# Two copies of the queries and an unrolled loop in place of one copy and a saved part, in a fused fp32 decoder

## The chip, the cores and the metric

The kernel runs on one core of one Trainium2 chip. Times are device microseconds (us) of one execution. TensorE (PE in the profile, PEld for its weight loads) multiplies matrices into PSUM, VectorE is DVE, ScalarE is ACT, GpSimd is POOL, and SyncE (SP) issues most of the transfers.

## The reference

Two decoder layers in fp32 on 32 sequences of 100 tokens with 256 features, each with self attention, cross attention to 361 context rows and a mixture of experts. The change touches the cross attention of layer 0 alone:

```python
x = x + _L0_xattn_ref(_layernorm(x, axis=-1), ctx_512, L0_xattn_Wq, L0_xattn_Wkv, L0_xattn_Wo)

def _L0_xattn_ref(x, z, Wq, Wkv, Wo):      # x (32, 100, 256), z (32, 361, 128)
    NUM_HEADS, HEAD_DIM = 16, 16
    SCALE = HEAD_DIM ** (-0.5)
    Q = (x @ Wq.T).reshape(B, xN, NUM_HEADS, HEAD_DIM)
    KV = (z @ Wkv.T).reshape(B, zN, 2, NUM_HEADS, HEAD_DIM)
    K, V = KV[:, :, 0], KV[:, :, 1]
    attn = jnp.einsum('bqhd,bkhd->bhqk', Q, K) * SCALE
    attn = jax.nn.softmax(attn, axis=-1)
    O = jnp.einsum('bhqk,bkhd->bqhd', attn, V).reshape(B, xN, DIM)
    return O @ Wo.T
```

## The kernel before

`tiled_cross_attention` (L1400) works in 16 turns of two sequences each (`TURNS = B // 2`). The heads of a turn make eight groups of four heads (`GROUPS = 8`): two sequences, two tiles `t` of 128 rows of the turned queries, and within a tile the even and the odd heads (`r`, `PAR = 2`). Each engine runs its own program over the turns, written as a turn ahead (`turn(-1, ...)`), a hardware loop `Fori` over the turns 0 to 14, and a last turn 15. The engines meet at semaphores alone.

A turn has eight steps n = 0 to 7. In each step four things are done for four different groups, so that a group travels through the steps (`SCORED, SHIFTED, TURNED, WEIGHED = 6, 4, 3, 2`):

- `scores` (L1557): PE multiplies the queries `qT` by the keys `kT`, four heads into two halves `s..0` and `s..1`; DVE takes the negated maxima of each half (`maxima`, L1771, the reduce is L1775).
- `turn_maxima` and `shift`, in even steps: PE turns the maxima of two groups, DVE adds them to the queries and writes `qS`.
- `turned_scores` (L1583, the matmul is L1594): PE makes the scores again with keys on the partitions and the maximum already taken off, into `p..0` and `p..1`; ACT takes the exponents of each half (`exponents`, L1720, the instruction is L1724).
- `weigh` (L1600, the matmul is L1613): PE multiplies the exponents by the values; ACT moves the sums out.

Between these stand the pieces of the turn (`PIECES`): projections for the next turn (`xT`, `q`, the keys `k..`, the values `v..`) and the output of this one (`r`, `t`, `y`). On PE the order within a step is scores, pieces, turned maxima in even steps, turned scores, weigh.

PSUM has eight banks. Six of them form three pairs, 0 to 2, which the halves `s` and `p` take in turn (`Pairs`, L201): a half occupies a pair until DVE or ACT has read it. The list of pairs is written out in L1454 to L1456. Steps 0 to 6 take the pairs n, n+1, n+2, n+3 modulo 3 for s0, s1, p0, p1; step 7 takes 7, 8, 7, 8 modulo 3, which is 1, 2, 1, 2. The step 0 that follows takes 0, 1, 2, 0. Ahead of any matmul of `scores` or `turned_scores`, PE waits for both of its halves' pairs:

```python
for half in range(2):
    sr.wait_free(pe, f"s{g}{half}", i)
```

ACT moves the new queries into `qT` in step 1 (`move_queries`, L1711). The group that is shifted in step 2 still belongs to the turn whose queries are then overwritten, so DVE copies its part into `kept` in step 0 (L1835), and ACT waits for that copy (`queries_kept`).

ACT and DVE of the turn ahead also issue or await the start of other work: ACT issues one 1,408 KB load of expert weights (`c_wgu`) per step in turn -1.

Of the kernel before, what the change touches and what calls it, by code (L numbers as in the profile page):

```python
# [200 lines left out]
class Pairs(Ring):  # L201
# [8 lines left out]

    def plan(self, names, pairs):
        self.bank = {name: pair % self.n for name, pair in zip(names, pairs)}
        self.order = {name: sum(self.bank[m] == self.bank[name] for m in names[:n]) for n, name in enumerate(names)}
        self.per = [sum(self.bank[m] == b for m in names) for b in range(self.n)]
        assert len(self.bank) == len(names) == len(pairs)
        self.base = [self.uses[self.first + 2 * b] for b in range(self.n)]
        return self
# [1182 lines left out]
def tiled_cross_attention(k, tiled, ahead_to, ahead_from, ahead_loaded):  # L1400
# [12 lines left out]
    GROUPS = 2 * G  # L1413
# [9 lines left out]
    with ExitStack() as ctx:  # L1423
# [10 lines left out]
        xT = sb("xT", [128, KC, 2, S])  # L1434
        qT = sb("qT", [128, T, PAR, 2 * S])
        kept = sb("kept", [128, PAR, S])
        kT = sb("kT", [128, 2, T, KEYS * CH])
# [8 lines left out]
        loaded, ctx_loaded = tiled.loaded, tiled.ctx_loaded  # L1446
        prepared, marks_made, queries_kept = sem("prepared"), sem("marks_made"), sem("queries_kept")
        passed, norm_step, den_ready = sem("passed"), sem("norm_step"), sem("den_ready")
        keys_marked = sem("keys_marked")

        def group(n, by):
            return (n + by) % GROUPS

        sr = Pairs(k, 0, 3).plan([f"{a}{group(n, by)}{half}" for n in range(GROUPS)  # L1454
                                  for a, by in (("s", SCORED), ("p", TURNED)) for half in range(2)],
                                 [n + x for n in range(GROUPS) for x in ((0, 1, 2, 3) if n < GROUPS - 1 else (0, 1, 0, 1))])  # L1456
        sr.ends(TURNS, [f"{a}{group(n, by)}{half}" for n in range(GROUPS)
# [12 lines left out]
        def back(n, by, i):  # L1470

            return i if n >= by else i - 1

        with nc.Block() as block:
# [19 lines left out]
            @block.gpsimd  # L1494
            def _(pool):
                layer_norm_rstd(pool, ln, 0)
                pool.memset(nmx[:], 0.0).then_inc(prepared, 1)
                pool.wait_ge(ln.xn_ready, 2)
                pool.memset(v[:], 0.0).then_inc(passed, 1)
                pool.wait_ge(passed, 1)  # L1500
                pool.memset(v[:, :, :, :, A:A + 1], 1.0).then_inc(prepared, 1)
                pool.wait_ge(marks_made, 2 + PAR)

                def mark_keys(m, i):
                    u, t = int(m[1]), int(m[2])
                    mr.wait_moved(pool, i, m)
                    pool.sem_inc(passed, 1)
                    for r in range(PAR):
                        pool.tensor_scalar(kM[:, u, t, r, :], kT[:, u, t, :], unmarked[:, r:r + 1], mark[:, r:r + 1],  # L1509
                                           ALU.mult, ALU.add).then_inc(keys_marked, 1)  # L1510

                def turn(i):
                    mark_keys("k00", i)
                    layer_norm_rstd(pool, ln, i + 2)
                    for m in KEY_PIECES[1:]:
                        mark_keys(m, i)

                turn(-1)
                with pool.Fori(0, TURNS - 1) as i:
                    turn(i)  # L1520

            @block.tensor
            def _(pe):
# [32 lines left out]

                def scores(n, i):  # L1557
                    g = group(n, SCORED)
                    u, tile, r = g // G, g % G // PAR, g % PAR
                    of = i if n + SCORED >= GROUPS else i - 1  # L1560
                    if g == 0:
                        mr.wait_moved(pe, of, "q")
                    if r == 0:
                        mr.wait_moved(pe, of, f"k{u}{tile}")
                    for half in range(2):
                        sr.wait_free(pe, f"s{g}{half}", i)
                    for a in range(TILES_R):
                        rows = slice(32 * a, 32 * a + 32)
                        last = pe.matmul(sr.one(f"s{g}{a // 2}", a % 2, S, CTX),  # L1569
                                         qT[rows, tile, r, u * S:(u + 1) * S],  # L1570
                                         kT[rows, u, tile, 0:CTX], start=True, stop=True)
                        if a % 2:
                            sr.fill_done(last, f"s{g}{a // 2}")
# [82 lines left out]

                def turn(i, this, nxt):
                    for n in range(GROUPS):
                        if ahead(n, SCORED, this, nxt):
                            scores(n, i)  # L1660
                        elif not this:
                            sr.pass_over_in(pe, i, *[f"s{group(n, SCORED)}{half}" for half in range(2)])
# [20 lines left out]
                pe.wait_ge(prepared, PREPARED)  # L1683
                turn(-1, False, True)
                with pe.Fori(0, TURNS - 1) as i:
                    turn(i, True, True)
                turn(TURNS - 1, True, False)

            @block.scalar
            def _(act):  # L1690
# [19 lines left out]

                def move_queries(i):  # L1711
                    if not isinstance(i, int) or i >= 0:
                        act.wait_ge(queries_kept, i + 1)
                    mr.wait_full(act, "q", i)
                    for r in range(PAR):
                        last = act.activation(qT[:, :, r, :], mr.at("q", 128, T, 2 * S), ACT.Copy,
                                              scale=parity[:, r:r + 1])
                    mr.move_done(last, "q")
# [11 lines left out]

                def piece(m, i):
                    if m == "xT":
                        move(mr, "xT", i, xT[:], mr.at("xT", 128, KC, 2, S))
                    elif m == "q":
                        move_queries(i)
                    elif m[0] == "k":
# [5 lines left out]

                def turn(i, this, nxt):
                    for n in range(GROUPS):
                        for m in PIECES[n]:
                            if this if m in OWN else nxt:
                                piece(m, i)
                        if ahead(n, TURNED, this, nxt):
                            exponents(n, i)
                        if ahead(n, WEIGHED, this, nxt):  # L1750
                            move_sums(n, i)
                        if not this:
                            load_ahead(n)

                act.wait_ge(marks_made, 1 + PAR)
                act.wait_ge(prepared, PREPARED)
                turn(-1, False, True)
                with act.Fori(0, TURNS - 1) as i:
                    turn(i, True, True)
                turn(TURNS - 1, True, False)  # L1760

            @block.vector
            def _(dve):
# [14 lines left out]

                def shift(n, i):
                    g = group(n, SHIFTED)  # L1780
                    u, tile = g // G, g % G // PAR
                    of = kept if g == GROUPS - PAR else qT[:, tile, :, u * S:(u + 1) * S]
                    mr.wait_full(dve, f"w{g}", i)
                    for r in range(PAR):
                        last = dve.scalar_tensor_tensor(qS[:, g // PAR % 2, r, :], mr.at(f"w{g}", 128, S),
                                                        mark[:, r:r + 1],
                                                        of[:, r, :],
                                                        ALU.mult, ALU.add)
# [30 lines left out]

                def turn(i, this, nxt):  # L1820
                    for n in range(GROUPS):
# [10 lines left out]
                        if n % PAR == 0 and ahead(n, SHIFTED, this, nxt):  # L1832
                            shift(n, i)
                        if this and n == 0:
                            dve.tensor_copy(kept[:], qT[:, T - 1, :, S:2 * S]).then_inc(queries_kept, 1)  # L1835
                        if nxt and n == 1:
# [5 lines left out]
                dve.tensor_reduce(parity[:], k.quarter_rows[:].rearrange("p (a r) -> p r a", r=PAR), AX.X, ALU.add)\  # L1842
                   .then_inc(marks_made, 1)
                statistics(0)
                apply(0)
                for r in range(PAR):
                    dve.tensor_reduce(mark[:, r:r + 1], k.ident[:].rearrange("p (a n) -> p n a", n=32)[:, 16 * (1 - r), :],
                                      AX.X, ALU.add).then_inc(marks_made, 1)
                dve.wait_ge(marks_made, 1 + PAR)
                dve.tensor_scalar(unmarked[:], mark[:], -1.0, 1.0, ALU.mult, ALU.add).then_inc(marks_made, 1)  # L1850
                dve.wait_ge(prepared, PREPARED)
                turn(-1, False, True)
                with dve.Fori(0, TURNS - 1) as i:
                    turn(i, True, True)
                turn(TURNS - 1, True, False)
        sr.done(TURNS)
# [1493 lines left out]
```

## Time and profile before

| | |
|---|---|
| median of 3 runs | 3380.69 us (3375.73, 3380.69, 3385.89) |
| profiled execution | 3375.73 us, span 3373.9 us |
| mean granted TensorE clock | 0.979 |
| busy over the span | PE 94%, PEld 70%, DVE 52%, ACT 45%, POOL 26% |
| the stage of the change | about 600 to 1136 us of the span |

The profile is of the fastest of the three runs. A share of busy time is an average over all stages. PE and PEld overlap, and ends of matmuls are modelled, so the start of one group of matmuls against the start of the next is the better measure of what PE spends. "Idle before" names what ended the idle time of an engine ahead of an instruction; "issue" means that nothing that the profile shows was waited for.

### The profile page before, as it was taken

The numbers are of one execution on the slowest core, as the hardware profiler recorded it, in microseconds if no ns is written. First come the engines' busy times: TensorE is split into PE (matmuls) and PEld (weight loads), VectorE is DVE, ScalarE is ACT, GpSimd is POOL, SyncE is SP. The second block draws the span as 40 slices with busy tenths as digits, with TensorE's granted clock in tenths as the row PEclk, the third lists the DMA queues.
The fourth block names the chain that finished last, engine by engine and source line by source line (L and its number), as shares of the span: only waits on it lengthen the run. The fifth ranks groups of instructions, "written<-read, shape, count | busy, mean of one in ns | idle before, by whom it ended". The sixth has DMA issues, their size and how long they took to land. (4 is left out here: it accounts for less than half of the span.)

```text
span 3373.9 us, 77810 instructions
## 1 busy us (share of the span) xinstructions
PE 3179.8 (94%) x26274; PEld 2353.6 (70%) x26275; DVE 1771.0 (52%) x4700; ACT 1516.6 (45%) x4278; POOL 869.3 (26%) x982
## 2 busy tenths in 40 slices
PE   8999999799999898999998989999999999998992
PEld 6777777466666666777776767777777777766871
DVE  4655555466666554222224655666666666663433
ACT  4555555355555321222222336666666666642220
POOL 1000000111111101333332110223323323346874
PEclk9999999899999899999999999999999999999996
DMA  8600000300000232111113000110000000125784
GB/s 263 185 0 0 0 0 0 145 13 11 11 13 9 91 104 78 32 29 32 29 23 94 0 0 8 35 29 20 19 11 12 17 10 12 29 72 145 210 223 135
DMA packets 136409, 181.31 MB, mean 54 GB/s; under 512 B 36157, under 2 KB 108602, under 8 KB 135309
## 3 DMA queue, kind: packets, MB, share of 16 engines
q1 hardware_dynamic: 84112, 133.96, 12.8%
q0 software_dynamic: 45760, 26.67, 4.9%
q10 hardware_dynamic: 6460, 19.66, 1.6%
q8 instruction: 49, 0.80, 0.1%
q14 instruction: 28, 0.22, 0.0%
HBM read 116.11 MB, written 103.61 MB: 65 GB/s over the span
## 5 line engine op out<-in xcount | busy, mean ns | idle before, releaser
L1309 DVE TENSOR_REDUCE e_nmx<-PS 128x1 f32<-128x361 f32 x416 | 221.4, 532 | 337.8 <-PE PS L1156 331.8
L931 POOL DMA_INDIRECT slot_rows<-r_row,r_rows_now x256 | 256.6, 1002 | 336.8 <-DVE e_p L1316 290.2
L1156 PE MATMUL PS<-e_cT,e_qT 128*128 128x361 f32 x832 | 332.2, 481 | 0.0
L1775 DVE TENSOR_REDUCE b_nmx<-PS 100x2 f32<-100x722 f32 x256 | 225.0, 906 | 178.5 <-PE PS L1569 178.5
L1261 ACT ACTIVATE e_pT<-PS 121x384 f32<-121x384 f32 (+1 forms) x416 | 199.4, 480 | 219.8 <-PE PS L1163 219.7
L2706 PE MATMUL PS<-c_wgu,c_tile_xT 128*128 x912 | 290.9, 462 | 7.4 <-issue 6.5
L1163 PEld LDWEIGHTS PS<-ident,e_p 128*121 128x121 f32 x1248 | 197.9, 184 | 96.2 <-ACT e_pT L1261 0.4
L1266 ACT ACTIVATE e_p<-PS,e_nmx 128x361 f32<-128x361 f32 x416 | 232.8, 560 | 35.7 <-DVE e_nmx L1309 35.6
L2706 PEld LDWEIGHTS PS<-c_wgu,c_tile_xT 128*128 128x128 f32 x912 | 169.8, 191 | 84.1 <-issue 9.4
L1156 PEld LDWEIGHTS PS<-e_cT,e_qT 128*128 128x128 f32 x832 | 145.3, 190 | 114.4 <-issue 107.7
L2970 POOL DMA_INDIRECT sum<-f_y,f_y_token x128 | 199.5, 1559 | 66.6 <-issue 54.6
L1724 ACT ACTIVATE b_pT<-PS 121x600 f32<-121x600 f32 x256 | 157.7, 668 | 111.7 <-PE PS L1594 111.7
L1163 PE MATMUL PS<-ident,e_p 128*121 128x128 f32 x1248 | 204.0, 273 | 0.3 <-ACT e_pT L1261 0.3
L1145 PE MATMUL PS<-e_wv,e_cT 128*121 128x512 f32 x384 | 196.5, 593 | 1.6 <-PEq L198 1.6
L557 ACT ACTIVATE a_sm<-a_sm,a_nmx 100x100 f32<-100x100 f32 x512 | 186.1, 369 | 13.8 <-DVE a_nmx L629 13.8
L1316 DVE TENSOR_SCALAR e_p<-e_p,e_rden 128x361 f32<-128x361 f32 x416 | 181.6, 437 | 14.8
L1509 POOL TENSOR_SCALAR b_kM<-b_kT,b_unmarked,b_mark 128x363 f32<-128x363 f32 x128 | 85.9, 681 | 348.1 <-ACT b_kT L1696 344.5
L2769 ACT ACTIVATE c_gated<-PS 128x352 f32<-128x352 f32 x114 | 53.0, 465 | 240.0 <-PE PS L2706 240.0
L2726 PE MATMUL PS<-c_wd,c_hT 128*128 x684 | 157.2, 379 | 0.7 <-DVE c_hT L2795 0.7
L1177 PE MATMUL PS<-e_pT,e_v 121*64 121x100 f32 x3072 | 146.0, 251 | 0.4 <-ACT e_pT L1261 0.4
L263 POOL TENSOR_TENSOR a_rstd<-a_var,minus_half 100x2 f32<-100x2 f32 x17 | 12.0, 705 | 515.6 <-DVE a_var L308 515.6
L1177 PEld LDWEIGHTS PS<-e_pT,e_v 121*64 121x64 f32 x3072 | 133.5, 137 | 8.4 <-ACT e_pT L1261 0.6
(347 smaller groups left out, 6516.2 us busy)
## 6 DMA issues: line engine op xcount, KB each, us to landing
f_w<-in_f_W SPq DMA_DIRECT2D x64, 384.0 KB, 3.5
slot_rows<-a_empty SPq DMA_DIRECT2D x1, 21504.0 KB, 65.3
f_xg<-slot_rows SPq DMA_DIRECT2D x64, 336.0 KB, 4.0
c_wgu<-in_c_GU ACTq DMA_DIRECT2D x8, 1408.0 KB, 7.3
sum<-X SPq DMA_DIRECT2D x2, 3200.0 KB, 57.2
f_sums<-sum SPq DMA_DIRECT2D x16, 400.0 KB
b_cT<-in_ctx_T SPq DMA_DIRECT2D x32, 181.5 KB, 2.3
e_cT<-in_ctx_T SPq DMA_DIRECT2D x32, 181.5 KB
```

The costliest lines, as they stand in the source:

```text
L557: act.activation(sm[:, h % 2, r, x, :], sm[:, h % 2, r, x, :], ACT.Exp, bias=nmx[:, h, r, x:x + 1], accum_out=den[:, h, r, x:x + 1]).then_ ...
L931: pool.indirect_dma_start(out=self.rows, in_=self.row[:, u, :], in_offset=None, out_offset=bass.IndirectOffsetOnAxis(ap=self.rows_now[:, u ...
L1145: mr.fill_done(pe.matmul(mr.at(v_name, KEYS, 512), cT[:, u, c * KEYS:(c + 1) * KEYS], wv[:, n * 512:(n + 1) * 512], start=True, stop=True) ...
L1156: sr.fill_done(pe.matmul(sr.at(f"s{m}", ROWS, CTX), qT[:, at:at + ROWS], cT[:, u, 0:CTX], start=True, stop=True), f"s{m}")
L1163: last = pe.transpose(tr.at(f"p{m}", KEYS, CH, ROWS)[:, c, :], p[:, m % NP, c * KEYS:(c + 1) * KEYS], k.ident[:])
L1177: last = pe.matmul(ob.at(o, 128, 4, S)[r * A:(r + 1) * A, j, :], v[:, u, c, h, :], pT[:, c, h * S:(h + 1) * S], start=(c == 0), stop=(c == ...
L1261: tr.move_done(act.activation(pT[:, :, at:at + rows], tr.at(f"p{m}", KEYS, CH, ROWS)[:, :, 0:rows], ACT.Copy), f"p{m}")
L1266: sr.move_done(act.activation(p[:, m % NP, 0:CTX], sr.at(f"s{m}", ROWS, CTX), ACT.Exp, bias=nmx[:, m:m + 1], accum_out=den[:, m:m + 1]), f ...
L1309: dve.tensor_reduce(nmx[:, m:m + 1], sr.at(f"s{m}", ROWS, CTX), AX.X, ALU.max, negate=True).then_inc(max_ready, 1)
L1775: sr.move_done(dve.tensor_reduce(nmx[:, g // PAR % 2, 2 * half:2 * half + 2, 16 * (1 - r)], sr.both(f"s{g}{half}", S, CTX), AX.X, ALU.max, ...
L2706: last = pe.matmul(banks.at(f"{a}{n}", 128, HALF), xT[:, c, :], wgu[:, bass.ds(now, 1), what, c, n * HALF:(n + 1) * HALF] .rearrange("p o ...
L2970: pool.indirect_dma_start(out=k.sums[n % 2].rearrange("s b d -> (s b) d"), in_=y[:, n % 4, half, :], in_offset=None, out_offset=bass.Indir ...
```

## The change

The queries get two copies, `qT[:, 0]` and `qT[:, 1]`, one for even turns and one for odd ones. The copy into `kept` and the wait for it go. Since which copy is meant has to be fixed in the code, the loop of PE, ACT and DVE is unrolled by two: `Fori` now runs 7 times over a body of two turns (0 to 13), and turns 14 and 15 are written out behind it. The written-out list of pairs goes as well: the 32 halves of a turn take the pairs in plain rotation, so step 7 takes 1, 2, 0, 1. Steps 0 to 6 keep their pairs. ACT starts after one mark (`parity`) instead of three.

```diff
@@ class Pairs
-    def plan(self, names, pairs):
-        self.bank = {name: pair % self.n for name, pair in zip(names, pairs)}
-        self.order = {name: sum(self.bank[m] == self.bank[name] for m in names[:n]) for n, name in enumerate(names)}
-        self.per = [sum(self.bank[m] == b for m in names) for b in range(self.n)]
+    def plan(self, names):
+        self.bank = {name: n % self.n for n, name in enumerate(names)}
+        self.order = {name: n // self.n for n, name in enumerate(names)}
+        self.per = [len(range(b, len(names), self.n)) for b in range(self.n)]
@@ tiled_cross_attention
-        qT = sb("qT", [128, T, PAR, 2 * S])
-        kept = sb("kept", [128, PAR, S])
+        qT = sb("qT", [128, 2, T, PAR, 2 * S])
...
-                                  for a, by in (("s", SCORED), ("p", TURNED)) for half in range(2)],
-                                 [n + x for n in range(GROUPS) for x in ((0, 1, 2, 3) if n < GROUPS - 1 else (0, 1, 0, 1))])
+                                  for a, by in (("s", SCORED), ("p", TURNED)) for half in range(2)])
...
+        def buffer(n, by, par):
+
+            return par if n + by < GROUPS else 1 - par
@@ PE
-                                         qT[rows, tile, r, u * S:(u + 1) * S],
+                                         qT[rows, buffer(n, SCORED, par), tile, r, u * S:(u + 1) * S],
...
-                turn(-1, False, True)
-                with pe.Fori(0, TURNS - 1) as i:
-                    turn(i, True, True)
-                turn(TURNS - 1, True, False)
+                turn(-1, 1, False, True)
+                with pe.Fori(0, (TURNS - 1) // 2) as m:
+                    for par in range(2):
+                        turn(2 * m + par, par, True, True)
+                turn(TURNS - 2, 0, True, True)
+                turn(TURNS - 1, 1, True, False)
@@ ACT (its loop changes as PE's does)
-                def move_queries(i):
-                    if not isinstance(i, int) or i >= 0:
-                        act.wait_ge(queries_kept, i + 1)
+                def move_queries(i, to):
                     mr.wait_full(act, "q", i)
                     for r in range(PAR):
-                        last = act.activation(qT[:, :, r, :], mr.at("q", 128, T, 2 * S), ACT.Copy,
+                        last = act.activation(qT[:, to, :, r, :], mr.at("q", 128, T, 2 * S), ACT.Copy,
...
-                act.wait_ge(marks_made, 1 + PAR)
+                act.wait_ge(parity_made, 1)
@@ DVE (its loop changes as PE's does)
-                    of = kept if g == GROUPS - PAR else qT[:, tile, :, u * S:(u + 1) * S]
...
-                                                        of[:, r, :],
+                                                        qT[:, buffer(n, SHIFTED, par), tile, r, u * S:(u + 1) * S],
...
-                        if this and n == 0:
-                            dve.tensor_copy(kept[:], qT[:, T - 1, :, S:2 * S]).then_inc(queries_kept, 1)
```

## Rows read from the trace of the kernel before

**Rows 1.** The page's first lines: span, busy time of each engine.
```profile
span 3373.9 us, 77810 instructions
PE 3179.8 (94%) x26274; PEld 2353.6 (70%) x26275; DVE 1771.0 (52%) x4700; ACT 1516.6 (45%) x4278; POOL 869.3 (26%) x982
```

**Rows 2.** Busy time by stretch: columns PE, PEld, DVE, ACT, POOL, PEclk, DMA share, GB/s.
```profile
639.70:671.90 32.20, 30.84 (x508) 19.99 (x508) 20.17 (x39) 16.93 (x39) 6.08 (x9) 1.00 0.19 61
671.90:704.00 32.10, 30.71 (x504) 19.83 (x504) 20.17 (x39) 16.84 (x39) 6.07 (x9) 1.00 0.04 12
...
640.00:1122.00 482.00, 460.88 (x7560) 297.71 (x7553) 302.59 (x585) 253.10 (x571) 91.08 (x135) 1.00 0.05 14
```

**Rows 3.** PE in order of time, step 7 and the step 0 behind it.
```profile
795.95 0.87 PE L1569 MATMUL PS<-b_kT,b_qT 32*100 32x361 f32 x8 [0.20 <-ACT b_pT L1724]
796.75 0.39 PE L1628 MATMUL PS<-ident,b_o 100*128 100x100 f32 x2
796.97 1.05 PE L1553 MATMUL PS<-b_wv,b_cT 128*121 128x256 f32 x4
797.86 1.03 PE L1637 MATMUL PS<-b_wo,b_oT 128*100 128x256 f32 x4
798.81 0.89 PE L1594 MATMUL PS<-b_qS,b_kM 32*121 32x100 f32 x24
799.63 0.72 PE L1613 MATMUL PS<-b_pT,b_v 121*32 121x100 f32 x24
800.46 0.87 PE L1569 MATMUL PS<-b_kT,b_qT 32*100 32x361 f32 x8
```

**Rows 4.** ACT in order of time, the exponents of step 7 and what follows.
```profile
799.74 1.23 ACT L1724 ACTIVATE b_pT<-PS 121x600 f32<-121x600 f32 x2 [1.02 <-PE PS L1594]
800.86 0.26 ACT L1696 ACTIVATE b_sums<-PS 128x100 f32<-128x100 f32 x1
```

**Rows 5.** Groups by line from 645 to 1126 us: what PE's weight loads and ACT waited for.
```profile
L1724 ACT ACTIVATE b_pT<-PS 121x600 f32<-121x600 f32 x240 | 147.8, 668 | 98.5 <-PE PS L1594 98.5
L1569 PEld LDWEIGHTS PS<-b_kT,b_qT 32*100 32x100 f32 x960 | 33.3, 159 | 41.4 <-ACT b_pT L1724 23.7 <-issue 12.0 <-DVE b_nmx L1775 5.8
```

**Rows 6.** DVE in order of time, maxima of step 7 in the same turn.
```profile
796.84 1.73 DVE L1775 TENSOR_REDUCE b_nmx<-PS 100x2 f32<-100x722 f32 x2 [0.97 <-PE PS L1569]
```

**Rows 7.** All engines in order of time, step 7 of turn -1.
```profile
636.10 1.12 PE L1553 MATMUL PS<-b_wv,b_cT 128*121 128x256 f32 x4
636.21 1.73 DVE L1775 TENSOR_REDUCE b_nmx<-PS 100x2 f32<-100x722 f32 x2 [3.56 <-PE PS L1569]
...
638.08 0.89 PE L1594 MATMUL PS<-b_qS,b_kM 32*121 32x100 f32 x24 [0.85 <-DVE b_nmx L1775]
```

**Rows 8.** DVE and ACT in order of time around the copy and the queries.
```profile
803.46 0.26 DVE L1835 COPY b_kept<-b_qT 128x200 f32<-128x200 f32 x1
807.00 1.08 ACT L1716 ACTIVATE b_qT<-PS,b_parity 128x400 f32<-128x400 f32 x2 [1.89 <-PE PS L1538]
```

**Rows 9.** All engines in order of time, the marks at the stage's start.
```profile
601.59 0.22 DVE L1847 TENSOR_REDUCE b_mark<-ident 128x1 f32<-128x4 f32 x2
606.43 0.50 ACT L1696 ACTIVATE b_xT<-PS 128x400 f32<-128x400 f32 x1 [12.26 <-PE PS L1529]
```

**Rows 10.** DMA queues from 645 to 672 us: packets, MB, share of 16 engines.
```profile
q8 instruction: 5, 0.08, 1.2%
q14 instruction: 1, 0.01, 0.1%
```

**Rows 11.** DMA queues from 671.9 to 1120 us, and its loads with their landing.
```profile
## 3 DMA queue, kind: packets, MB, share of 16 engines
q1 hardware_dynamic: 3888, 5.02, 4.3%
issues: line engine op xcount, KB each, median us to landing
b_cT<-in_ctx_T SPq DMA_DIRECT2D x27, 181.5 KB, 2.3
```

**Rows 12.** PE's weight loads in order of time, step 0: idle before and its cause.
```profile
800.46 0.27 PEld L1569 LDWEIGHTS PS<-b_kT,b_qT 32*100 32x100 f32 x8 [0.32 <-ACT b_pT L1724]
801.25 0.37 PEld L1529 LDWEIGHTS PS<-ident,b_xn 100*128 100x128 f32 x4 [0.53 <-issue]
```

More of the change, by code:

```diff
@@ L209, in __init__ @@
         self.moved = [k.moved[first + 2 * b] for b in range(n)]
-    def plan(self, names, pairs):
-        self.bank = {name: pair % self.n for name, pair in zip(names, pairs)}
-        self.order = {name: sum(self.bank[m] == self.bank[name] for m in names[:n]) for n, name in enumerate(names)}
-        self.per = [sum(self.bank[m] == b for m in names) for b in range(self.n)]
-        assert len(self.bank) == len(names) == len(pairs)
+    def plan(self, names):
+        self.bank = {name: n % self.n for n, name in enumerate(names)}
+        self.order = {name: n // self.n for n, name in enumerate(names)}
+        self.per = [len(range(b, len(names), self.n)) for b in range(self.n)]
+        assert len(self.bank) == len(names)
         self.base = [self.uses[self.first + 2 * b] for b in range(self.n)]
@@ L1446, in tiled_cross_attention @@
         loaded, ctx_loaded = tiled.loaded, tiled.ctx_loaded
-        prepared, marks_made, queries_kept = sem("prepared"), sem("marks_made"), sem("queries_kept")
+        prepared, parity_made, marks_made = sem("prepared"), sem("parity_made"), sem("marks_made")
         passed, norm_step, den_ready = sem("passed"), sem("norm_step"), sem("den_ready")
@@ L1501, in _ @@
                 pool.memset(v[:, :, :, :, A:A + 1], 1.0).then_inc(prepared, 1)
-                pool.wait_ge(marks_made, 2 + PAR)
+                pool.wait_ge(marks_made, 3)
                 def mark_keys(m, i):
@@ L1555, in values, with scores @@
                     mr.fill_done(last, f"v{u}{c0}")
-                def scores(n, i):
+                def scores(n, i, par):
                     g = group(n, SCORED)
@@ L1655, in piece, with turn @@
                         out(int(m[1]), i)
-                def turn(i, this, nxt):
+                def turn(i, par, this, nxt):
                     for n in range(GROUPS):
                         if ahead(n, SCORED, this, nxt):
-                            scores(n, i)
+                            scores(n, i, par)
                         elif not this:
@@ L1729, in move_sums, with piece @@
                     move(mr, f"o{g}", i, sums[:, g // G, g % G, :], mr.at(f"o{g}", 128, S))
-                def piece(m, i):
+                def piece(m, i, par):
                     if m == "xT":
@@ L1734, in piece @@
                     elif m == "q":
-                        move_queries(i)
+                        move_queries(i, 1 - par)
                     elif m[0] == "k":
@@ L1741, in piece, with turn @@
                         move(mr, m, i, oT[:, int(m[1])], mr.at(m, 128, KC, S))
-                def turn(i, this, nxt):
+                def turn(i, par, this, nxt):
                     for n in range(GROUPS):
@@ L1746, in turn @@
                             if this if m in OWN else nxt:
-                                piece(m, i)
+                                piece(m, i, par)
                         if ahead(n, TURNED, this, nxt):
@@ L1753, in turn @@
                             load_ahead(n)
-                act.wait_ge(marks_made, 1 + PAR)
+                act.wait_ge(parity_made, 1)
                 act.wait_ge(prepared, PREPARED)
[L1757 to L1760, printed above, removed]
+                turn(-1, 1, False, True)
+                with act.Fori(0, (TURNS - 1) // 2) as m:
+                    for par in range(2):
+                        turn(2 * m + par, par, True, True)
+                turn(TURNS - 2, 0, True, True)
+                turn(TURNS - 1, 1, True, False)
             @block.vector
@@ L1777, in maxima, with shift @@
                                  f"s{g}{half}")
-                def shift(n, i):
+                def shift(n, i, par):
                     g = group(n, SHIFTED)
                     u, tile = g // G, g % G // PAR
-                    of = kept if g == GROUPS - PAR else qT[:, tile, :, u * S:(u + 1) * S]
                     mr.wait_full(dve, f"w{g}", i)
@@ L1818, in apply, with turn @@
                     norm_apply(dve, ln, t, [X[:, 2 * t + u, :] for u in range(2)])
-                def turn(i, this, nxt):
+                def turn(i, par, this, nxt):
                     for n in range(GROUPS):
@@ L1832, in turn @@
                         if n % PAR == 0 and ahead(n, SHIFTED, this, nxt):
-                            shift(n, i)
-                        if this and n == 0:
-                            dve.tensor_copy(kept[:], qT[:, T - 1, :, S:2 * S]).then_inc(queries_kept, 1)
+                            shift(n, i, par)
                         if nxt and n == 1:
@@ L1842, in _ @@
                 dve.tensor_reduce(parity[:], k.quarter_rows[:].rearrange("p (a r) -> p r a", r=PAR), AX.X, ALU.add)\
-                   .then_inc(marks_made, 1)
+                   .then_inc(parity_made, 1)
                 statistics(0)
@@ L1848, in _ @@
                                       AX.X, ALU.add).then_inc(marks_made, 1)
-                dve.wait_ge(marks_made, 1 + PAR)
+                dve.wait_ge(marks_made, 2)
                 dve.tensor_scalar(unmarked[:], mark[:], -1.0, 1.0, ALU.mult, ALU.add).then_inc(marks_made, 1)
                 dve.wait_ge(prepared, PREPARED)
[L1852 to L1855, printed above, removed]
+                turn(-1, 1, False, True)
+                with dve.Fori(0, (TURNS - 1) // 2) as m:
+                    for par in range(2):
+                        turn(2 * m + par, par, True, True)
+                turn(TURNS - 2, 0, True, True)
+                turn(TURNS - 1, 1, True, False)
         sr.done(TURNS)
```

## The prediction

> **What bounds the kernel now.** I read the page first, for the span and the busiest engine: PE is busy 94% of 3373.9 us [rows 1]. Then the busy time by stretch, to find the stage of the change and its limit: from 640 to 1122 us, the 15 looped turns, PE is busy 460.9 of 482 us at the full clock (granted 1.00, so 2.4 GHz), DVE 302.6, ACT 253.1, POOL 91.1, and a turn takes 32.15 us [rows 2]. The reader is to see that what does not reach PE's order costs nothing here, and that every tenth that PE waits is paid once per turn.
>
> Next the order in time of PE beside ACT, because the pairs of banks tie them together. The two exponents of step 7 run from 799.74 for 1.23 us in all, 0.668 us each [rows 4, 5]. So the first ends at 799.74 + 0.67 = 800.41 and the second at 800.97. The scores of the next step 0 start at 800.46, 0.05 behind the first exponent; the weight load ahead of them names that exponent as its releaser [rows 3, 12]. The same holds in all steps: the groups by line show 23.7 us of idle time of these weight loads put down to ACT's exponents [rows 5]. PE's work between turned scores and scores (weigh, 0.72 us) covers one exponent almost exactly, and not two.
>
> **The change, part by part.**
>
> *The pairs.* I wrote down, for steps 6, 7 and the next 0, which half had each pair last. Steps 1 to 6 are the same in both kernels. Before, in step 7, p0 and p1 take the pairs of s0 and s1 of the same step, so they wait for DVE's second maximum; and in step 0, s0 takes the pair of step 6's p1, s1 that of step 7's p0, so the scores wait for the first exponent. After, in step 7, p0 takes the pair of step 6's p1 and p1 that of s0, as in every other step; and in step 0, s0 takes the pair of step 7's p0 and s1 that of step 7's p1. PE waits for both pairs ahead of the first matmul, so the scores now wait for the second exponent. That is a wait moved from step 7 to step 0, and the question is which of the two is covered.
>
> What it costs in step 0: the second exponent ends 0.56 us behind the first (1.23 - 0.67), and only weigh lies between. The scores move from 800.46 to about 801.02. Behind them on PE are xT, k00, the turned maxima and the turned scores, all of this turn, whose inputs come from PE itself or lie ready; ACT's own xT waits for PE. So nothing gives the 0.56 back. It is paid at 16 steps 0 (turns 0 to 15): 16 x 0.56 = 9.0 us.
>
> What it saves in step 7: the second maximum ends at 796.84 + 1.73 = 798.57, and the turned scores start at 798.81 [rows 3, 6]. They follow y1, four matmul records of 256 columns, which start 0.95 us earlier; the four such records of v10 ahead of it take 797.86 - 796.97 = 0.89. So at most 0.06 a turn could be wait, 0.9 us over 15; I take 0, as the semaphore came 0.24 earlier than the start. Only in turn -1, which has one piece in step 7, is the wait bare: the turned scores start at 638.08 behind 0.85 us of idle, right after the second maximum (636.21 + 1.73 = 637.94) [rows 7]. With the change they need only the first maximum, 0.9 earlier: -0.85 us once. The pairs together: +8.1 us.
>
> *The copy.* The copy into kept (0.26 us a turn on DVE) ends at 803.72, and ACT moves the queries at 807.00 when PE has made them; it waited 1.89 us for PE [rows 8]. The wait for the copy was over 3 us early and DVE has 12 us of idle time a turn, so both go for nothing: 0. Were the cover gone, it would be 0.26 a turn, 4 us; nothing in the rows makes it late.
>
> *ACT's start.* The marks are made at 601.8, and ACT's first move at 606.43 waits for PE [rows 9]: 0.
>
> *The longer body.* The trace shows how the code gets to the core. In the loop's first turn the instruction queue q8 fetches five packets of 16 KB (0.08 MB), and in the 448 us of the fourteen turns that follow none at all [rows 10, 11]. A turn of PE is 504 weight loads and 504 matmuls [rows 2], 39 DVE and 39 ACT instructions, so q8 is PE's, and a body of four to five blocks stays where PE reads it. The first turn, with its fetches, is as long as the next (32.2 and 32.1 us), so a fetch in straight code is free. The new body has 2016 matmul and load instructions and spans nine to ten blocks. No row shows nine blocks stay. If they don't, the block at the top of the loop is gone when PE jumps back, and PE stands until it is fetched, six times in seven rounds.
>
> The price of one such jump, bounded by rows: a packet of 16 KB takes 1.2% of 16 x 27 us over 5, 1.04 us [rows 10], the least that a fetch can take; a load of the context lands 2.3 us after its issue [rows 11]. The jump is reached after the last matmuls are handed to PE, between 799.63 and 800.35 [rows 3]; I take 799.8. To get going again PE needs some 0.5 us, as the idle "issue" 0.53 at a change of operation shows [rows 12]. With 2.3 that gives 802.6 against 801.02: 1.6 us, rounded to 1.5 as part of the restart runs beside the weigh. With 1.04 it is 801.34, 0.3 us. At the far end two fetches in a row are needed, because the top may lie close to a block's border: 2.3 + 1.04 + 0.5 lands at 803.6, 2.6 us, with 2.9 as the bound. And 0 if the body stays. I take the fetch as needed, since the body is twice any that these rows show held, and the price nearest to a whole transfer: 6 x 1.5 = 9.0 us. The ends are 0 and 17.4.
>
> The Trainium skill bears on this in "Runtime: NRT & Kernel Launch", section "Instruction fetch mechanics". It says that instruction memory is refilled in 16 KiB blocks of 256 instructions, that PE's holds 2048 of them, and that a taken branch out of what is held has to wait for a fetch. The trace agrees in the size of the packets; that 2048 is the limit no run here shows. By that figure an estimate: 2016 matmul and load instructions plus the semaphore and register ones pass 2048, so every jump back would miss.
>
> *Moved and unchanged.* The jump itself is taken 6 times instead of 14, hidden behind the wait for the exponent; turn 14 written out needs fewer register sums. Both 0. No transfer is issued at another place, and no queue is passed. ACT's and DVE's bodies double too, to 78 instructions of work each; their queue q14 fetched one block in the first turn.
>
> **The sum.** +9.0 - 0.85 + 9.0 = +17.1 us. On the profiled execution, 3375.7 + 17.1 = 3392.8. That one is the fastest of three runs and 5.0 below their median, so against the median of 3380.7 it is 3397.8 us.
>
> **The rivals.**
>
> *The body stays in place.* For it: every loop entry in the rows fetches once and never again. Against it: that is shown for five blocks only. Then only the pairs count: 3380.7 + 8.1 = 3388.8, 0.24%, just inside what a measurement of this kernel can tell from no change (0.3%, 10.1 us). Chance 0.22.
>
> The same page of the Trainium skill, read the other way, calls fetches mostly hidden by the pace of issue; that is the case of straight code, and the 32.2 us of the first turn agrees.
>
> *The fetch costs more.* The block at the top and the one behind it come one after the other, 2.9 us a jump: 8.1 + 17.4 = 25.5, so 3406.2 us. For it: a top that lies in a block's last quarter leaves less than a microsecond of code before the next. Against it: a second fetch may run beside the work of the first. Chance 0.15.
>
> *Not slower.* The freed wait in step 7 starts the turned scores, and with them both exponents and the next scores, early enough to pay for the second exponent. It happens in step 7 alone and decides when the start comes forward by 0.56 us. The rows leave at most 0.06, because y1 fills the time. If the modelled ends hid a whole 0.6 a turn, it would be 15 x 0.6 + 0.85 against 9.0: -0.9 us, 3379.8 us, provided the body stays too. Chance 0.05.
>
> **How the numbers follow.** Forecast 0.58 (3397.8, its own range 3391 to 3401), body stays 0.22, dearer fetch 0.15, not slower 0.05. The range of 3385 to 3411 holds the first three with a spread of some 4 us of the median on either side. Slower by over 0.3% (above 3390.8): nearly all of the forecast and of the dearer fetch, and a quarter of the second, 0.77. Within 0.3%: 0.20. Faster: 0.03.
>
> **What would show it.** The scores of every step 0 start just behind the second exponent, with 0.5 to 0.6 us more idle, put down to ACT's exponent; in step 7 the turned scores start no earlier against y1. Turn -1's step 7 loses its 0.85 us of idle. Odd turns begin with that wait alone and are some 32.7 us long; even turns inside the loop carry the fetch as well. q8 has about nine packets in every round of the loop, some 60 more in all, and PE has idle time behind each jump put down to issue or its sequencer. The forecast is wrong if q8 stays silent after the first round, if the idle time at the jump is under 0.3 or over 3 us, or if some later wait shrinks by what step 0 lost.

## The result: 1.6% slower, and the profile after

The changed kernel takes 3436.11 us (median of 4 runs, 3424.18 to 3444.72) against 3381.77 for before beside it. The ratio is 1.016, 95% interval 1.0125 to 1.0195, some 54 us. The sign was forecast, the size not: 3397.8 with a range up to 3411 was expected.

The page of the changed kernel, its first lines and the two instruction queues. They answer to [rows 1] and, for the queue, to [rows 10, 11].

```profile
span 3432.2 us, 77662 instructions
PE 3200.4 (93%) x26274; PEld 2364.1 (69%) x26275; DVE 1767.5 (51%) x4684; ACT 1515.0 (44%) x4278; POOL 866.3 (25%) x982
...
q8 instruction: 123, 2.02, 0.2%
q14 instruction: 29, 0.24, 0.0%
```

PE does the same 26274 matmuls, and q8 brings 123 blocks where it brought 49. The span is 58.3 us longer in this execution. From the scores of turn 0 to those of turn 15 it is 528.0 us against 482.3, so 45.7 of them lie in the loop.

PE in order of time around one jump back (991 to 1004 us) and around the odd turn's step 0 behind it. Columns as in [rows 3], to which they answer.

```profile
990.73 0.89 PE L1596 MATMUL PS<-b_qS,b_kM 32*121 32x100 f32 x24
991.55 0.72 PE L1615 MATMUL PS<-b_pT,b_v 121*32 121x100 f32 x24
995.75 0.98 PE L1571 MATMUL PS<-b_kT,b_qT 32*100 32x361 f32 x8 [3.48 <-issue]
998.69 0.93 PE L1531 MATMUL PS<-ident,b_xn 100*128 100x100 f32 x4 [1.95 <-issue]
999.41 1.46 PE L1549 MATMUL PS<-b_cT,b_wk 128*128 128x363 f32 x2
1000.67 0.37 PE L1581 MATMUL PS<-ident,b_nmx 100*128 100x100 f32 x1
1000.97 1.55 PE L1596 MATMUL PS<-b_qS,b_kM 32*121 32x100 f32 x24
1002.46 1.06 PE L1615 MATMUL PS<-b_pT,b_v 121*32 121x100 f32 x24
1003.44 0.87 PE L1571 MATMUL PS<-b_kT,b_qT 32*100 32x361 f32 x8
...
1030.71 0.72 PE L1615 MATMUL PS<-b_pT,b_v 121*32 121x100 f32 x24
1032.19 0.87 PE L1571 MATMUL PS<-b_kT,b_qT 32*100 32x361 f32 x8 [0.76 <-ACT b_pT L1726]
```

Read it in three parts. Before the scores of the even turn PE stands 3.48 us with nothing to wait for that the profile shows. It then gets the scores done and stands again, 1.95 us, ahead of xT. And behind that, up to 1003.44, every group of matmuls is slow: the 24 turned scores take 1.55 us instead of 0.89. At the odd turn there is no jump, and the scores wait 0.76 us for the exponent, as the pair term said.

The busy time by stretch of the same time, columns as in [rows 2], shows what the slow matmuls are.

```profile
992.30:995.70 3.40, 0.00 (x0) 0.00 (x0) 0.00 (x0) 0.73 (x3) 0.00 (x0) 1.00 0.02 5
995.70:998.70 3.00, 0.99 (x9) 0.31 (x9) 1.73 (x2) 0.00 (x0) 0.00 (x0) 0.61 0.03 5
998.70:1003.40 4.70, 4.70 (x55) 3.42 (x55) 0.55 (x2) 1.82 (x4) 1.30 (x2) 0.52 0.02 3
1003.40:1032.20 28.80, 27.09 (x450) 17.63 (x443) 17.82 (x34) 15.06 (x35) 4.58 (x7) 1.00 0.06 15
```

PE does nothing for 3.4 us. Its granted clock is still 1.00 for the first half us of the scores; then it falls to the lower of its two levels (1.2 GHz), so that the means over the two stretches are 0.61 and 0.52, and it is back at 1.00 behind 1003.4. In [rows 2] it never left 1.00. Each of the two idle times also has one packet of 16 KB in it: 5 GB/s over 3.4 us and over 3.0 us. The second packet starts as PE gets going again:

```profile
995.70:996.20 0.50, 0.45 (x8) 0.29 (x8) 0.00 (x0) 0.00 (x0) 0.00 (x0) 1.00 0.15 33
```

Waits of PE over the stage in the changed kernel (640 to 1170 us), then in before (640 to 1122 us): in total, times, longest.

```profile
PE PS L1571 <- issue: 20.8, 6, 3.6
PE PS L1571 <- ACT b_pT L1726: 14.3, 45, 0.8
PE PS L1531 <- issue: 9.0, 6, 2.0
```

```profile
PE PS L1569 <- ACT b_pT L1724: 8.7, 45, 0.2
```

Six jumps, six idle times of 3.5 us and six of 1.5 on average. Before has nothing on issue. The slow clock is read from the start of xT (801.25 in before [rows 12]) to the scores behind it, in before

```profile
804.54 0.87 PE L1569 MATMUL PS<-b_kT,b_qT 32*100 32x361 f32 x8 [0.19 <-ACT b_pT L1724]
```

It costs 1003.44 - 998.69 = 4.75 us against 804.54 - 801.25 = 3.29, 1.46 at this jump. At the six jumps this stretch lasts 4.59 to 4.84 us, 8.6 us more in all. Sum: 20.8 + 9.0 + 8.6 + (14.3 - 8.7) = 44.0 of the 45.7 us.

### The profile page after: what moved, and what is told of

It is laid out like the page before. It is cut to its first block and busy times, and to the rows that moved or that the text cites. A ratio compares the mean times of both kernels' runs of the same rounds, so it can differ in the third digit from the quotient of the medians.

```text
span 3432.2 us, 77662 instructions
## 1 busy us (share of the span) xinstructions
PE 3200.4 (93%) x26274; PEld 2364.1 (69%) x26275; DVE 1767.5 (51%) x4684; ACT 1515.0 (44%) x4278; POOL 866.3 (25%) x982
## 5 line engine op out<-in xcount | busy, mean ns | idle before, releaser
L1571 PE MATMUL PS<-b_kT,b_qT 32*100 32x361 f32 x1024 | 116.4, 523 | 47.4 <-issue 20.8
```

## Experiments

All ratios are to the kernel before in the same chip's runs (medians 3386.8 to 3387.9 us there), with 95% intervals.

**The pairs alone** (`pairs_only`), before with the plain rotation.

```diff
-  [n + x for n in range(GROUPS) for x in ((0, 1, 2, 3) if n < GROUPS - 1 else (0, 1, 0, 1))])
+  [n + x for n in range(GROUPS) for x in range(4)])
```

> The kernel before with one edit: the 32 halves take the three pairs in plain rotation. Jump theory (nearly all of the 58 us of the changed kernel comes from the jump back over a body that PE's instruction memory no longer holds): only the pair term is here, the scores of every step 0 start behind the second exponent instead of the first, 16 x 0.56 us, less 0.85 us in turn -1, so +8 us, a turn of 32.7 us, 49 packets on the instruction queue. Pair theory (the new order of the pairs sets off a chain of waits that costs most of it): +40 us or more, with idle time of PE spread over several steps.

3395.39 us, ratio 1.0027 (1.0013 to 1.0040), +9 us. PE in order of time at a step 0:

```profile
801.41 0.72 PE L1613 MATMUL PS<-b_pT,b_v 121*32 121x100 f32 x24
802.89 0.87 PE L1569 MATMUL PS<-b_kT,b_qT 32*100 32x361 f32 x8 [0.75 <-ACT b_pT L1724]
...
835.61 0.87 PE L1569 MATMUL PS<-b_kT,b_qT 32*100 32x361 f32 x8 [0.75 <-ACT b_pT L1724]
```

From weigh to scores it is now 1.48 us against 0.83 in [rows 3], and a turn is 32.72 us against 32.15: +0.57, where 0.56 was worked out. The pair theory is out. Step 7 of turn -1, in before its scores (the turned scores start at 638.08 [rows 7]), then its scores and turned scores with the new pairs:

```profile
634.63 1.54 PE L1569 MATMUL PS<-b_kT,b_qT 32*100 32x361 f32 x8
```

```profile
634.21 1.54 PE L1569 MATMUL PS<-b_kT,b_qT 32*100 32x361 f32 x8
...
636.84 0.89 PE L1594 MATMUL PS<-b_qS,b_kM 32*121 32x100 f32 x24
```

That is 2.63 us instead of 3.45: 0.82 saved, where 0.85 was worked out.

**The longer body alone** (`pe_body_of_two`), on PE only; the same edit with 3 for 2 and no turn 14 is `pe_body_of_three`.

```diff
-  with pe.Fori(0, TURNS - 1) as i:
-      turn(i, True, True)
+  with pe.Fori(0, (TURNS - 1) // 2) as m:
+      for n in range(2):
+          turn(2 * m + n, True, True)
+  turn(14, True, True)
```

> The kernel before with one edit: PE's loop alone runs 7 times over a body of two turns, turn 14 written out; queries, saved part, pairs, ACT and DVE as before. Jump theory: +40 to +46 us, six jumps back of about 3.6 us each as in the changed kernel, a second idle stretch of 1.5 to 2 us one block later, and slower matmuls behind it; some 74 more packets on the instruction queue. Pair theory, and the theory that the doubled bodies of ACT and DVE count: within 3 us of before.

> The kernel before with PE's cross attention loop run 5 times over a body of three turns: four jumps instead of six. Theory that each jump has its price: 4/6 of the +45 us that the stage lost with the body of two, +30 us. Theory that the price goes with the blocks fetched (12 to 13 a round, five rounds, about as many in all as before): +45 us again.

With two turns 3429.12 us, ratio 1.0146 (1.0116 to 1.0176), +49 us; with three 3418.52 us, 1.0084 (1.0065 to 1.0102), +28 us. The waits of PE in the stage, first for two turns, then for three:

```profile
PE PS L1569 <- issue: 23.6, 6, 4.2
PE PS L1529 <- issue: 9.6, 6, 1.9
```

```profile
PE PS L1569 <- issue: 13.6, 4, 3.5
PE PS L1529 <- issue: 6.8, 4, 2.3
```

The body alone makes nearly the whole loss, with the saved part, the single copy, the pairs, ACT and DVE untouched. Four jumps cost 4/6 of six, though q8 fetched almost as many blocks (117 against 123): the price is one of jumps, not of blocks. In the two traces a round with a jump is 6.5 to 8.9 us longer than its turns are in before, 7 to 8 us on average.

**No loop on PE** (`pe_straight`), and **the changed kernel with PE's loop written out** (`change_pe_straight`).

```diff
-  with pe.Fori(0, TURNS - 1) as i:
+  for i in range(TURNS - 1):
       turn(i, True, True)
```

> The kernel before with one edit: PE's 15 turns are written out, without a loop. Jump theory: no jump, so nothing is paid, though every block is fetched: within 4 us of before, with some 60 more packets on the instruction queue, one after another. Theory that fetching itself costs (each block delays PE, looped or not): +30 us or more, as there are about as many fetches as in the changed kernel.

> The changed kernel with one edit: PE's turns 0 to 13 are written out instead of looped by two; two copies of the queries, rotation of the pairs, ACT and DVE looped by two. Jump theory: of the 58 us only the pair term is left, +8 us against before, as in the kernel with the pairs alone. Theory that the two copies, the doubled bodies of ACT and DVE or the register sums cost: well over +12 us.

3391.98 us, ratio 1.0016 (1.0005 to 1.0028), +5 us, with 106 blocks fetched; and 3400.85 us, ratio 1.0040 (1.0024 to 1.0056), +14 us. Without the jump 40 of the 54 us of the change are gone. The two copies and the doubled bodies of ACT and DVE cost nothing that shows: 14 is 9 for the pairs and 5 for the straight code, and in the traces a turn of it is 33.16 us, which is 32.15 of before, 0.57 for the pairs and 0.44 for the straight code. PE's longest wait in the stage is named again, first in the straight kernel, then in the changed one made straight:

```profile
PE PS L1569 <- ACT b_pT L1724: 23.2, 122, 0.2
```

```profile
PE PS L1571 <- ACT b_pT L1725: 32.0, 121, 0.8
```

The 5 us were not expected. They aren't idle time on issue: a turn is 32.59 us, 0.44 longer, and every scores shows 0.18 to 0.19 us of idle time behind the exponent, 122 of them, where before only 45 did. In the straight code the wait is against a constant; the weight loads of the scores then start 0.11 us behind the end of the exponent in each step, while in before, where it is against a register's value, it is 0.05 in five of eight steps and 0.11 in three. `pe_body_of_two` fetches its blocks in every round too; in the odd turns of its loop it is 0.05 us in five steps as in before, and in its turn 14, which is written out, 0.11 in all eight. So the cost goes with the straight form, not with the fetches. Whether the constant is what makes it slower wasn't tried.

**The same in another stage** (`self_attn_by3`, `self_attn_by5`, `linear_attn_by5`): the loops of PE in the self attention of layer 0 and in the linear attention of layer 1. The edit is shown for three turns; the other two have 5 for 3.

```diff
-  with pe.Fori(0, TURNS - 1) as i:
-      turn(i, True, True)
+  with pe.Fori(0, (TURNS - 1) // 3) as m:
+      for n in range(3):
+          turn(3 * m + n, True, True)
```

> The kernel before with one edit in another stage: in the self attention of layer 0 PE's loop runs 5 times over a body of three turns, 3 x 585 = 1755 instructions in the trace. Theory that PE's memory holds some 2048 instructions: the body is held or just missed, as it touches eight blocks of 256 and the next one is fetched ahead. Held: within 3 us of before. Missed: four jumps of 3.5 us and a second stretch each, +14 to +28 us. Theory that any loop with a body over one turn is slow: +14 us or more too, but then the next kernel with five turns in the body costs half of it only.

> The same with a body of five turns, 2925 instructions, run 3 times. Theory of the lost block: two jumps back, each of 3.5 us and a second stretch with slow matmuls behind it, 6 to 7 us a jump, +12 to +14 us in that stage. Theory that the cost belongs to the cross attention (its pairs, its weights on 32 rows): within 3 us of before.

> The kernel before with PE's loop in the linear attention of layer 1 run 3 times over a body of five turns, 5 x 292 = 1460 instructions, which touches seven blocks with the one fetched ahead. The cross attention with five to six blocks touched kept its code, the self attention with eight touched and a ninth ahead lost it. Theory that about eight blocks are held, the one ahead among them: no long jump, no more than 12 to 14 packets on the instruction queue over before, time within 5 us. Theory that the limit lies at six: two jumps of 3.5 us, +6 to +14 us.

Self attention by three: 3403.92 us, ratio 1.0046 (1.0033 to 1.0059), +16 us for four jumps. By five: 3393.34 us, 1.0017 (1.0004 to 1.0030), +6 us for two. Linear attention by five: 3389.37 us, 0.9999 (0.9981 to 1.0018), no difference. Around one jump of the self attention by three, PE in order of time and then the stretches:

```profile
258.40 0.91 PE L471 MATMUL PS<-a_pT,a_v 100*64 100x100 f32 x16
262.51 1.03 PE L449 MATMUL PS<-a_kT,a_qT 64*100 64x100 f32 x16 [3.21 <-issue]
263.47 0.93 PE L414 MATMUL PS<-ident,a_xn 100*128 100x100 f32 x4
```

```profile
259.00:262.50 3.50, 0.31 (x8) 0.13 (x5) 0.05 (x1) 0.50 (x1) 0.00 (x0) 1.00 0.02 5
262.50:266.00 3.50, 3.48 (x30) 3.33 (x31) 2.04 (x3) 1.24 (x3) 0.00 (x0) 0.61 0.02 5
266.00:270.00 4.00, 4.00 (x33) 3.64 (x32) 1.35 (x3) 3.91 (x20) 0.00 (x0) 0.92 0.02 4
```

The stall isn't a matter of the cross attention. Here there is one idle time of 3.2 us and the slow clock behind it, and no second: within the stage a jump costs 4.7 us by three and 4.8 by five. The 6 to 7 us a jump that was expected by five, +12 to +14 us, did not come, and +6 us lies between the two theories. The trace shows why: the stall is there at both jumps, 9.6 us in all within the stage, but without the second idle time.

Both theories, a lost block and "any longer loop", give half the price for two jumps instead of four, so the kernel by five can't tell them apart; the linear attention by five can. The instruction queue over one round of the self attention by three (147.2 to 258.9 us), then over the two rounds of the linear attention by five from its first jump back on (1882 to 1994 us):

```profile
q8 instruction: 9, 0.15, 0.6%
```

```profile
q8 instruction: 1, 0.02, 0.1%
```

The body of some 1460 instructions kept its code, that of 1755 lost it. The longest body in the kernel before has about 1080. A body of 1460 needs six blocks of 256 at least, and a round by three brings nine. So PE's memory holds six blocks or more and fewer than nine. The Trainium skill states 2048 instructions for PE, eight blocks ("Runtime: NRT & Kernel Launch", section "Instruction fetch mechanics"). The traces agree with eight, but a body under 2048 instructions is not safe for that: the one of 1755 was refetched in every round.

**The changed kernel with the old pairs** (`change_old_pairs`).

> The changed kernel with one edit: the written-out list of pairs of before. Theory that the stall at the jump and the wait for the second exponent lie on top of each other: the pairs save only at the odd turns and at turns 14, so 8 x 0.57 = 4.6 us less than the changed kernel, with the even turns of the loop as before. Theory that both add: 16 x 0.57 = 9 us less.

3437.11 us, ratio 1.0144 (1.0113 to 1.0174), not to be told from the changed kernel. In the trace the loop is 1.7 us shorter. PE's waits:

```profile
PE PS L1572 <- issue: 23.3, 6, 4.1
PE PS L1532 <- issue: 9.7, 6, 2.2
PE PS L1572 <- ACT b_pT L1727: 9.1, 47, 0.2
```

The exponents cost 5.2 us less, and the stalls at the jump 3.2 us more. So at even turns the stall covers the pair term, as expected; but of the 4.6 us that the odd ones were to save only 1.7 are left in the trace. Why the stall is 0.4 us longer with the old pairs stays open.

**The wait taken apart** (`split_wait`, `split_both_waits`, `halves_apart`). Since the trace had shown that every scores starts right behind an exponent which only its second half needs, PE's wait was split.

```diff
-  for half in range(2):
-      sr.wait_free(pe, f"s{g}{half}", i)
   for a in range(TILES_R):
+      if a % 2 == 0:
+          sr.wait_free(pe, f"s{g}{a // 2}", i)
```

`split_both_waits` does this for the turned scores too; `halves_apart` splits the scores' wait and makes the turned scores of heads 0 and 1 before those of heads 2 and 3.

> The kernel before with one edit: ahead of the scores PE waits for the pair of the first half alone, and for that of the second half (the one that an exponent still holds) ahead of the third matmul. If the first exponent is what ends last ahead of every scores, as the rows of before show (0.05 to 0.11 us behind it in all eight steps), PE saves 0.5 to 1.1 us a turn: -8 to -16 us. Rival: the extra semaphore instruction between the matmuls, which run side by side on four groups of rows, costs as much as the wait: within 4 us.

> The kernel before with the wait for the pairs split by half, ahead of the scores and ahead of the turned scores. The split ahead of the scores alone saved 0.56 us a turn. Theory that in step 5 the turned scores wait for the first maximum (0.2 us, behind it by 0.115): another 0.1 to 0.2 us a turn, -8 to -10 us against before. Rival: nothing more, or worse by the extra instruction, -5 to -7 us.

> The kernel before with the scores' wait split, and the turned scores made one half after the other instead of four heads side by side, so that the first exponent can start half a group sooner. Theory that the chain through ACT's exponents still sets part of the turn: faster than the split alone, -10 us or more against before. Rival: four matmuls of 32 rows run side by side on PE and two do not fill it, so each group of 24 takes longer (0.82 us start to start now, up to 1.6), 8 x 0.2 us or more a turn, +20 us or more.

Scores' wait split: 3381.59 us, ratio 0.998 (0.997 to 0.999), -6 us. Both split: 3374.54 us, ratio 0.996 (0.9946 to 0.9974), -13 us, the fastest kernel of the study. Halves apart: 3395.25 us, 1.0022 (1.0006 to 1.0038). PE in order of time, both waits split, then halves apart:

```profile
800.12 0.89 PE L1594 MATMUL PS<-b_qS,b_kM 32*121 32x100 f32 x24
800.94 0.72 PE L1613 MATMUL PS<-b_pT,b_v 121*32 121x100 f32 x24
801.59 1.02 PE L1569 MATMUL PS<-b_kT,b_qT 32*100 32x361 f32 x8
```

```profile
803.10 1.18 PE L1593 MATMUL PS<-b_qS,b_kM 32*121 32x100 f32 x24
804.21 0.72 PE L1612 MATMUL PS<-b_pT,b_v 121*32 121x100 f32 x24
```

From weigh to scores it is 0.65 us instead of 0.83, but the scores take 1.02 instead of 0.87, as their second half still waits: a turn is 31.58 us, 0.57 less. That is the low end of what was expected of the first split, and its median of -6 us stays short of the -8. In both kernels with a split wait the turn is the same (31.59 and 31.58), so in the trace the second split brings nothing, which was the rival; their intervals touch, and the further 7 us between their medians aren't explained. With the halves apart 24 turned scores take 1.11 us start to start instead of 0.82, the rival's side, though a third and not twice as long, and +7 us instead of +20; a turn is 32.77 us.

## Why the prediction was wrong

- **The pairs, +8.1 us: right.** Measured +9 for the pairs alone, the step 0 term at 0.57 for 0.56 us a turn, step 7 without gain, and 0.82 for 0.85 us in turn -1. In the changed kernel the stall covers the term at the even turns of the loop. The sum had allowed for that, as it took a jump's price from 801.02 on, behind the second exponent.
- **The copy and ACT's start, 0: right**, by the changed kernel made straight.
- **The body is lost and PE stands at six jumps: right.** It was taken as the likelier case, against the rival that it stays.
- **"6 x 1.5 = 9.0 us", the ends 0 and 17.4: this is the step that failed.** The price of a jump was mis-sized. From scores to scores, two turns with a jump last 71.54 us on average in the changed kernel, and two turns with the pairs alone 2 x 32.72: a jump costs 6.1 us on top of the pairs, 36.6 us in all, where 1.5 and 9.0 were taken. Three parts make most of it. The idle time at the jump is 3.5 us, 2.7 more than the second exponent leaves: the term took 2.3 for the fetch and 0.5 to get going, 2.8 from the jump to the scores, and by the same reckoning (991.55 + 0.17 to 995.75) it is 4.0. The second idle time is a stall of its own of 1.5 us. A second fetch stood only in the dearer rival; that this is one is read from the single packet in it and wasn't tried. And a third part was in no term and no rival: PE goes on at half its clock, 1.4 us. The prediction had itself named an idle time of over 3 us at the jump as a sign that its forecast was wrong.
- **The far bound was built from the same two rows.** A load's landing and a packet bounded the fetch alone, and what an idle PE does next was taken as nothing. The trace of before shows it where the stage starts: PE stands 4.68 us, and behind that the four transposes of xT take 0.90 us instead of 0.56, at a granted clock of 0.50.

```profile
605.41 0.90 PE L1529 MATMUL PS<-ident,b_xn 100*128 100x100 f32 x4 [4.68 <-PEq L198]
606.00:612.00 6.00, 4.35 (x12) 2.98 (x10) 0.09 (x1) 0.98 (x2) 1.97 (x3) 0.50 0.55 193
```

- **"A fetch in straight code is free": right.** The idle time on issue is absent from both straight kernels. That straight code costs 0.44 us a turn through its waits was not foreseen.
- **The packets.** About nine a round were expected; it is eleven in a round (991 to 1063.4 us), and 74 more in all.

## What to carry to other kernels

Count the instructions of PE's loop body before unrolling it: in this kernel bodies of up to some 1460 in the trace (matmuls, weight loads, semaphore and register instructions together) cost nothing, and from 1755 each jump back costs 5 to 8 us. To price a stall of PE like these of 3.4 us, add the time at the lower clock behind it to the idle time. Where an engine waits for two buffers ahead of work that needs them one after the other, put each wait where its buffer is first used; here that was worth 0.2% for the scores alone and 0.4% for both, of which the stage's trace shows 0.57 us a turn, as much as the list of pairs costs.

## What was not expected of the hardware

- After 3.4 us of idle time the granted clock was 1.00 for another half us, and then at the lower level for most of the next 7.2 us in the cross attention (means of 0.61 and 0.52 over the 7.7 us). In the self attention its mean was 0.61 over the 3.5 us behind the idle time.
- A taken jump to code that is no longer held keeps PE idle for 3.2 to 4.2 us, while one 16 KB packet takes 1.04 us [rows 10].
- In straight code, where the wait is against a constant, the weight loads of the scores start 0.11 us behind the exponent's end in every step; in the loop, with a register's value, it is 0.05 us in five steps of eight.
- The stages that the change doesn't touch moved by up to 10 us between single executions, with no relation to the edit, so the parts of the loop are taken from each trace's own stage.
